# A transformer layer in float32: x staged in long runs, T1 behind half the chunks, twelve matmuls ahead of the first product, another order at the end

**Profile.** One profiled execution on the slowest core, in us unless ns is written; L12 is line 12 of the kernel. 1 busy time (PEld: TensorE's weight loads), 2 busy tenths in 40 slices (PEclk: granted clock), 3 DMA queues, 4 the chain that ended last, 5 costly groups with the idle time before them and its releaser, 6 DMA issues.

```text
span 1249.8 us, 15689 instructions; the slowest of 8 cores (1246.1 to 1249.8 us)
## 1 busy us (share of the span) xinstructions
PE 1232.3 (99%) x5738; PEld 997.3 (80%) x5738; DVE 695.6 (56%) x717; ACT 288.2 (23%) x436; POOL 493.3 (39%) x354
## 2 busy tenths in 40 slices
PE   7999999999999999999999999999999999999997
PEld 6887767888888777788888867688888876778886
DVE  5539566743535856654524767674534396565213
ACT  2120424311122133321112123332111202332110
POOL 6435033653343422363352523343454161334540
PEclk9899999999999999999999999999999999999999
DMA  8132132432543142241341204114333320113411
GB/s 242 44 92 68 50 109 79 117 119 69 142 128 101 35 129 73 68 136 68 116 154 68 102 34 135 68 69 142 127 101 101 121 82 7 62 68 113 157 68 68
DMA packets 29866, 119.68 MB, mean 96 GB/s; under 512 B 2528, under 2 KB 8928, under 8 KB 18784
## 3 DMA queue, kind: packets, MB, share of 16 engines
q1 hardware_dynamic: 29792, 118.68, 30.0%
HBM read 110.28 MB, written 8.39 MB: 95 GB/s over the span
## 4 chain that ended last, share of the span: by engine, by line
PE 94%; DVE 2%; DVEq 2%; issue 1%; POOL 0%; DMA 0%; ACT 0%; POOLq 0%; SPq 0%; ACTq 0%
PE psD L281 80%; PE psD L350 5%; PE psN L379 3%; PE psS L364 3%; PE psO L390 1%; PE psS L445 1%; PE psD L476 0%; PE psN L468 0%; POOL sumx L1104 0%; DVEq L571 0%; DVE xn L677 0%; DMA xn<-xin 0%; DVEq L581 0%; DVE tbuf L570 0%; DVE xn L669 0%
## 5 line engine op out<-in xcount | busy, mean ns | idle before, releaser
L281 PE MATMUL psD<-tbuf,wslot 128*128 128x256 f32 x2176 | 493.0, 382 | 2.5 <-DVE pbuf L558 1.1
L281 PEld LDWEIGHTS psD<-tbuf,wslot 128*128 128x128 f32 x2176 | 413.3, 191 | 74.8 <-issue 19.1
L1090 POOL TENSOR_TENSOR wslot<-wslot 128x512 f32<-128x512 f32 x84 | 117.3, 1397 | 689.7 <-DMA wslot<-w_all 689.7
L1092 POOL TENSOR_TENSOR wslot<-wslot 128x512 f32<-128x512 f32 x84 | 124.9, 1486 | 12.6 <-issue 0.9
L1096 POOL TENSOR_TENSOR wslot<-wslot 128x512 f32<-128x512 f32 x84 | 121.1, 1442 | 11.9
L1094 POOL TENSOR_TENSOR wslot<-wslot 128x512 f32<-128x512 f32 x84 | 124.3, 1480 | 0.0
L281 PE MATMUL psD<-xkr,wslot 128*128 128x256 f32 x512 | 116.0, 382 | 0.0
L281 PE MATMUL psD<-xry,wslot 128*128 128x256 f32 x512 | 115.3, 381 | 0.0
L281 PEld LDWEIGHTS psD<-xkr,wslot 128*128 128x128 f32 x512 | 96.0, 190 | 24.2 <-issue 11.8
L281 PE MATMUL psD<-qbuf,wslot 128*128 128x256 f32 x512 | 113.8, 379 | 0.0
L281 PE MATMUL psD<-kact,wslot 128*128 128x256 f32 x512 | 113.8, 379 | 0.0
(11 more groups left out here) (149 smaller groups left out, 1030.8 us busy)
## 6 DMA issues: line engine op xcount, KB each, us to landing
wslot<-w_all SPq DMA_DIRECT2D x86, 1024.0 KB, 7.5
xry<-xin SPq DMA_DIRECT2D x4, 2048.0 KB, 16.6
xn<-xin SPq DMA_DIRECT2D x3, 2048.0 KB, 17.4
yout<-xry SPq DMA_DIRECT2D x8, 512.0 KB, 11.3
yout<-xry SPq DMA_DIRECT2D x16, 256.0 KB, 10.2
wslot<-w_all SPq DMA_DIRECT2D x4, 512.0 KB, 8.0
xn<-xin SPq DMA_DIRECT2D x8, 136.0 KB, 3.9
xn<-xin SPq DMA_DIRECT2D x8, 128.0 KB, 6.0
```

What stands on the lines that cost most here:

```text
L281: mm = e.matmul(ps[:, 256 * i:256 * i + 256], slot[:, 512 * quad + 128 * c:512 * quad + 128 * c + 128], rhs[:, c, :], start=(first and i = ...
L1090: e.tensor_tensor(s1, a21, a22, op=ALU.add)
L1092: e.tensor_tensor(s2, s1, a11, op=ALU.subtract).then_inc(s_s12, 1)
```

**Old kernel.**

| what | before |
|---|---|
| median of 3 runs | 1250.74 us (1250.0 to 1291.78) |
| profiled execution, own time | 1251.3 us |
| profiled execution, span of the slowest core | 1249.8 us |
| spans of the 8 cores | 1246.1 to 1249.8 us |
| mean granted TensorE clock of the cores | 0.996 to 0.998 |
| TensorE matmul, busy | 1232.3 us (99%) |
| VectorE, ScalarE, GpSimd, busy | 56%, 23%, 39% |

**Computes.**

```python
x = L0_attn_x                                   # [4, 4096, 1024], float32
xn = _layernorm(x, axis=-1)
x = x + _L0_attn_ref(xn, wq, wk, wv, wo, q_norm_w, k_norm_w) \
      + _L0_ffn_ref(xn, W_r, W_k, W_v, mu_r, mu_k)
# attention: 16 heads of 64, 4 key/value heads, RMS-normed q and k, a slope by head,
#            each query sees itself and the 16 tokens before it
# ffn: r = sigmoid(xr @ W_r.T); k = square(relu(xk @ W_k.T)); out = r * (k @ W_v.T),
#      xr and xk mix each token with the one before it
```

**Patch.** The first tile's x comes in four transfers, two for each part, from an input that the host has laid out so that a partition's run of four chunks is contiguous; they land in `xry` and `xkr`, which are free at that time, and the centring writes from there into `xn`. The sum over the chunks of the first part goes from GpSimd to VectorE. In the second part VectorE centres and scales four chunks, makes T1, and then does the other four and T2. ScalarE runs one small Square ahead of the loads. TensorE runs twelve matmuls of 128 columns ahead of the first product; the halo's A11 and A12 products go to another PSUM tile and ahead of `p2`. In the last unit of the last tile `p3` goes ahead of `p4`; `p4` writes another PSUM tile and is multiplied and added on its own in two steps. The later tiles' x loads read the new layout.

```diff
     XSTAGE = [xry, xkr]
...
         for h, (lo, n) in enumerate(PARTS):
-            for ci in range(NCH):
-                e.dma_start(out=xnc(ci, lo, n), in_=xin3[:, ci, lo:lo + n]).then_inc(s_x0[h][ci], 16)
-                if h == 0 and ci == 0:
-                    e.dma_start(out=vec[:, :], in_=c_vec[:, :]).then_inc(s_vec, 16)
+            for i in range(2):
+                e.dma_start(out=XSTAGE[h][:, 4 * n * i:4 * n * i + 4 * n],
+                            in_=xin[:, NCH * lo + 4 * n * i:NCH * lo + 4 * n * i + 4 * n]).then_inc(s_x0[h][i], 16)
+            if h == 0:
+                e.dma_start(out=vec[:, :], in_=c_vec[:, :]).then_inc(s_vec, 16)
...
-        e.wait_ge(s_y, 96 * NT)
+        for i in range(2):
+            e.wait_ge(s_post, 10 * NT + i + 1)
+            e.dma_start(out=yout3[:, 6 + i, TILE * (NT - 1):TILE * (NT - 1) + 256],
+                        in_=xry3[:, 6 + i, 0:256]).then_inc(s_y, 16)
+        e.wait_ge(s_y, 96 * NT + 32)
...
+        def p4_last(tt, j):
+            e.wait_ge(s_mask, NSTEP * tt + NSTEP)
+            e.wait_ge(s_t, 4 * (5 * tt + PROD[j]) + 4)
+            t4 = tparts(tt, PROD[j])[3]
+            for i, pos in enumerate(LOADS[j]):
+                slot = wslots[(NLOAD * tt + pos) % 4]
+                for c in range(4):
+                    mm = e.matmul(psS[:, 512 * i:512 * i + 256],
+                                  slot[:, 512 * QA22 + 128 * c:512 * QA22 + 128 * c + 128], t4[:, c, :],
+                                  start=(c == 0), stop=(c == 3))
+                mm.then_inc(s_tail, 1)
...
+        for i in range(12):
+            e.matmul(psD[BANK["G3", 0, KQ][0]][:, 0:128], onesd[:, :], onesd[:, :], start=True, stop=True)
         front(0, KQ)
         for tt in range(NT):
             if tt == 0:
-                p2(tt, KQ)
                 slot = wslots[0]
-                e.wait_ge(s_bhd, 1)
+                e.wait_ge(s_xn, 2)
...
-                        e.matmul(psN[:, 0:HALO], slot[:, 512 * quad + 128 * c:512 * quad + 128 * c + 128],
+                        e.matmul(psS[:, 0:HALO], slot[:, 512 * quad + 128 * c:512 * quad + 128 * c + 128],
                                  rhs[:, c, :], start=(i == 0 and c == 0), stop=(i == 1 and c == 3))
+                p2(tt, KQ)
+                e.wait_ge(s_bhd, 1)
                 e.wait_ge(s_s12, 1)
...
-                p4(tt, j)
-                p3(tt, j)
+                if tt + 1 < NT or j != W1:
+                    p4(tt, j)
+                    p3(tt, j)
+                else:
+                    p3(tt, j)
+                    p4_last(tt, j)
...
+        x0, x1 = (v3(XSTAGE[h][:, 0:NCH * n], n) for h, (_, n) in enumerate(PARTS))
+        acc = v3(ksq[:, 0:2 * n0], n0)
+        e.wait_ge(s_x0[0][0], 16)
+        e.tensor_tensor(acc, x0[:, 0:2, :], x0[:, 2:4, :], op=ALU.add)
+        for i in range(2, 4):
+            e.wait_ge(s_x0[0][1], 16)
+            e.drain()
+            e.tensor_tensor(acc, acc, x0[:, 2 * i:2 * i + 2, :], op=ALU.add)
+        e.drain()
+        e.tensor_tensor(sumx[:, 0:n0], acc[:, 0], acc[:, 1], op=ALU.add).then_inc(s_sumx0, 1)
...
         ln_variance(1, PART_PS[0][1], 0, n0)
-        ln_centre(0, 4, PART_PS[0][0], 0, n0)
-        ln_centre(4, 8, PART_PS[0][0], 0, n0)
+        centre_first(0, 0, 4)
         ln_reciprocal(1, 0, n0)
         e.drain()
         ln_scale(0, 4, 0, n0).then_inc(s_xn, 1)
-        ln_variance(2, PART_PS[1][1], l1, TT)
-        ln_scale(4, 8, 0, n0).then_inc(s_xn, 1)
-        ln_centre(0, 8, PART_PS[1][0], l1, TT)
+        centre_first(0, 4, 8)
+        e.drain()
+        ln_scale(4, 8, 0, n0).then_inc(s_xn, 1)
+        ln_variance(2, PART_PS[1][1], l1, TT)
+        centre_first(1, 0, 4)
         e.drain()
         e.tensor_tensor(v3(bhd, HALO), ...).then_inc(s_bhd, 1)
         ln_reciprocal(2, l1, TT)
         e.drain()
-        ln_scale(0, 8, l1, TT)
+        ln_scale(0, 4, l1, TT)
         e.drain()
-        t12(0, XN)
+        e.tensor_tensor(t1, raw[:, 0:4, 256:512], raw[:, 0:4, 0:256], op=ALU.subtract).then_inc(s_t, 1)
+        centre_first(1, 4, 8)
+        e.drain()
+        ln_scale(4, 8, l1, TT)
+        e.drain()
+        e.tensor_tensor(t2, raw[:, 4:8, 256:512], t1, op=ALU.subtract).then_inc(s_t, 1)
         t3(0, XN)
         t4(0, XN)
...
+        for i in range(2):
+            st = 6 + i
+            e.wait_ge(s_tail, i + 1)
+            e.tensor_tensor(ct3[:, 2 + i, 0:256], psS[:, 512 * i:512 * i + 256], xkr3[:, st, 0:256], op=ALU.mult)
+            e.drain()
+            e.tensor_tensor(xry3[:, st, 0:256], xry3[:, st, 0:256], ct3[:, 2 + i, 0:256], op=ALU.add).then_inc(s_post, 1)
...
+        e.wait_ge(s_init, 1)
+        e.activation(qstd[:, 0:32], ones32[:, :], AF.Square)
```

More of the change, by code:

```diff
@@ L69, in build_program @@
     nc = bass.Bass("TRN2", target_bir_lowering=False, dynamic_dma_scratch_size=1024)
-    xin = nc.dram_tensor("xin", [D, CORE_T + HALO], F32, kind="ExternalInput").ap()
+    xin = nc.dram_tensor("xin", [128, NCH * (CORE_T + HALO)], F32, kind="ExternalInput").ap()
     yout = nc.dram_tensor("yout", [D, CORE_T], F32, kind="ExternalOutput").ap()
@@ L132, in tparts @@
         return t4[:, 0], t4[:, 1], t3, t4[:, 3]
+    XSTAGE = [xry, xkr]
     sqparts = [kact, tbufs[1]]
@@ L155, in build_program @@
     s_const, s_vec, s_init, s_x = sem("const"), sem("vec"), sem("init"), sem("x")
-    s_x0 = [[sem("x0h%dc%d" % (h, i)) for i in range(NCH)] for h in range(2)]
-    s_wa, s_sumx = sem("wa"), sem("sumx")
+    s_x0 = [[sem("x0h%dc%d" % (h, i)) for i in range(2)] for h in range(2)]
+    s_wa, s_sumx0, s_sumx1 = sem("wa"), sem("sumx0"), sem("sumx1")
     s_w = [sem("w0"), sem("w1"), sem("w2"), sem("w3")]
@@ L175, in build_program @@
     s_kact, s_r = sem("kact"), sem("r")
-    s_xres, s_post, s_y = sem("xres"), sem("post"), sem("y")
+    s_xres, s_post, s_y, s_tail = sem("xres"), sem("post"), sem("y"), sem("tail")
     PARTS = [(0, HALO + 256), (HALO + 256, 256)]
@@ L195, in load_w, with x_piece, x_tile @@
             e.dma_start(out=dst, in_=w_all[128 * pos:128 * pos + 128, :]).then_inc(s_w[n % 4], 16)
-        xin3 = xin.rearrange("(c p) t -> p c t", p=128)
+        def x_piece(lo, n):
+            return xin[:, NCH * lo:NCH * lo + NCH * n].rearrange("p (c t) -> p c t", t=n)
+        def x_tile(tt):
+            return x_piece(HALO + TILE * tt, TILE)
         yout3 = yout.rearrange("(c p) t -> p c t", p=128)
         for h, (lo, n) in enumerate(PARTS):
-            for ci in range(NCH):
-                e.dma_start(out=xnc(ci, lo, n), in_=xin3[:, ci, lo:lo + n]).then_inc(s_x0[h][ci], 16)
-                if h == 0 and ci == 0:
-                    e.dma_start(out=vec[:, :], in_=c_vec[:, :]).then_inc(s_vec, 16)
+            for i in range(2):
[3 more added lines that the diff above has]
+                e.dma_start(out=vec[:, :], in_=c_vec[:, :]).then_inc(s_vec, 16)
         for n in range(2):
@@ L216, in sync_program @@
             u = NU * tt
-            cols = slice(TILE * tt, TILE * tt + TILE)
             e.wait_ge(s_p3, u + KQ + 1)
@@ L234, in sync_program @@
                 e.wait_ge(s_halo, tt + 1)
-                e.dma_start(out=xn3[:, :, HALO:TT],
-                            in_=xin3[:, :, HALO + TILE * (tt + 1):HALO + TILE * (tt + 2)]).then_inc(s_x, 16)
+                e.dma_start(out=xn3[:, :, HALO:TT], in_=x_tile(tt + 1)).then_inc(s_x, 16)
             e.wait_ge(s_p3, u + F1 + 1)
@@ L245, in sync_program @@
             load_w(tt, 17)
-            e.dma_start(out=xry3, in_=xin3[:, :, HALO + TILE * tt:HALO + TILE * (tt + 1)]).then_inc(s_xres, 16)
+            if tt == 0:
+                for (lo, n), skip in zip(PARTS, (HALO, 0)):
+                    e.dma_start(out=xry3[:, :, lo + skip - HALO:lo + n - HALO],
+                                in_=x_piece(lo, n)[:, :, skip:n]).then_inc(s_xres, 8 * 2)
+            else:
+                e.dma_start(out=xry3, in_=x_tile(tt)).then_inc(s_xres, 16)
             e.wait_ge(s_p3, u + O0 + 1)
@@ L258, in sync_program @@
                 st = slice(4 + 2 * w, 6 + 2 * w)
+                first = 256 if tt + 1 == NT and w == 1 else 0
                 e.wait_ge(s_post, 10 * tt + 5 + 3 * w)
-                e.dma_start(out=yout3[:, st, cols], in_=xry3[:, st, :]).then_inc(s_y, 16)
+                e.dma_start(out=yout3[:, st, TILE * tt + first:TILE * tt + TILE],
+                            in_=xry3[:, st, first:TILE]).then_inc(s_y, 16)
                 st = slice(2 * w, 2 * w + 2)
@@ L410, in tensor_program @@
                          start=(ci == 0), stop=(ci == NCH - 1))
-            e.wait_ge(s_sumx, h + 1)
+            e.wait_ge((s_sumx0, s_sumx1)[h], 1)
             e.matmul(PART_PS[h][0], onesd[:, :], sumx[:, lo:lo + n], start=True, stop=True).then_inc(s_stat, 1)
+        for i in range(12):
+            e.matmul(psD[BANK["G3", 0, KQ][0]][:, 0:128], onesd[:, :], onesd[:, :], start=True, stop=True)
         front(0, KQ)
@@ L442, in tensor_program @@
             p6(tt, QM)
+            if tt == 0:
```

(49 more changed lines are left out.)

**Outcome.** New time over old: 0.9962, so close to no change.

The changed kernel takes 1245.83 us (median of 8 runs, lowest 1244.82) against 1250.73 us before (8 runs, lowest 1249.64); the ratio is 0.9962, 95% interval 0.9951 to 0.9973. That is 4.9 us less, within 2% of the time before, where 11 us had been forecast. In some executions of every kernel here one die ran at a lower clock and the time was far higher; the medians of 8 count these, while the ratios and the times given further down leave them out (there the changed kernel's median is 1245.25 us, of six executions).

A forecast was written before the change was run, and what follows sets the result against it. TensorE was taken to bound the kernel almost everywhere, with gains only at the two ends: start 3.7 + 2.7 - 1.3 + 2.4 = 7.5 us, end 3.5, together 11 us. Predicted 1239.5 us, range 1234.5 to 1244.5.

The forecast's parts named there:

- The mean product near 8.5, 3.7 us earlier: At the start: four long transfers and VectorE's sum in four wide adds bring the mean product from 12.22 to near 8.5.
- 2.7 us off VectorE's path to T1: At the start: half the late centring (2.27) and half the late scaling (3.25) come after T1, taking 2.7 us off.
- T2 gives back 1.3: At the start: T2 comes later behind T1, costing about 1.3 us, since the first product covers the rest.
- 2.4 of the 3.6 us of the clock: First product on differences: 6.9 us against 3.3 for the next; 2.4 us gained, averaging over keeping and losing the clock.
- 3.5 us at the end: Last unit: the swap removes a 1.12 us wait; two shorter steps and a smaller store save some 2.4 us more.
- Slower by a lost clock over five products: Reordered TensorE falls to the lower clock for five more products, 3.4 us each, ending near 1259 us; slower: chance 0.01.

**Why the prediction was wrong.**

The kernel gained 4.9 us, a ratio of 0.9962 (0.9951 to 0.9973), where 11 us were forecast. On the slowest core, whose span fell by 6.1 us in the profiled executions, the terms of the forecast came out like this (us gained):

| step | forecast | measured |
|---|---|---|
| the mean product (the layer norm's mean, from the sum over the chunks of x) starts earlier | 3.7 | -1.8 |
| from there to T1's end | 2.7 | 2.6 |
| from T1's end to the product that reads it | 0 | -0.5 |
| from that product to the fifth: T2 later (-1.3), clock (2.4) | 1.1 | 2.4 |
| tiles between | 0 | 0.8 |
| end | 3.5 | 2.6 |

The step that failed is the first: the mean product came 1.8 us later instead of 3.7 earlier. That term alone is 5.5 us off, the others together 0.6 the other way. The mean product stands in TensorE's order behind the variance products (the squares' sums), which start when the first piece of x is there and took 6.22 us, and TensorE works without a pause from there on: no wait for VectorE is left ahead of the product on T1. The second thing that the forecast put at nothing would have held the gain back anyway: between the second mean product and the product on T1 TensorE's own list takes 13.5 to 13.6 us, and the second mean product cannot start before GpSimd has summed the second part of x, which on the slowest core is at 16.8 us.

What the kernel did gain comes from the shorter end, 2.6 us by the traces of the slowest cores (with the old end alone put back the kernel took 1247.65 and 1248.62 us, where the changed kernel's median is 1245.25), and from the clock kept at the first product on differences (S1 with T1), 2.4 us on the slowest core up to the fifth product.

- "The mean product near 8.5, 3.7 us earlier": wrong. It came at 13.97 on the slowest core, where it had been at 12.22. Three things were left out. The four long transfers brought the last of the first part of x forward by only 0.6 us (first read at 9.11, before at 9.67), and VectorE's sum of it was ready at 11.21, only 0.9 ahead of GpSimd's. The first piece of x, now 544 KB, is first read at 4.9 to 5.1 us on one core of each pair of neighbours and at 6.7 to 7.3 on the other; in pieces of two chunks all eight cores had theirs by 4.8 us, and holding back later transfers changed nothing. That would fit a path that the neighbours share. "HBM Reference" of the Trainium skill says under "Specifications (TRN2)" that the two cores of a pair share the bandwidth of their memory. No run here let one core of a pair run alone, so the sharing itself is not shown. Then the variance products: they begin after a pause of 4.36 us and take 6.22 us for sixteen rows; they take 3.90 when sixteen small matmuls at the start, instead of four, keep TensorE busy until shortly before x lands, and the mean product then comes by 11.7 us on all cores.
- "2.7 us off VectorE's path to T1": right on the slowest core. From the mean product to T1's end it took 31.68 - 12.22 = 19.5 us before and 30.87 - 13.97 = 16.9 after; in the mean of the eight cores 19.1 and 17.3. But with the mean product earlier, TensorE is the one to wait for: with it brought to 11.7 us at the latest by sixteen matmuls at the start, T1 was ready by 29.7 us on all cores, the product that reads it started 0.8 to 1.7 us behind it, and the time stayed at 1245.55 us.
- "T2 gives back 1.3" and "2.4 of the 3.6 us of the clock": together 1.1 forecast. From the start of the first product on differences to the fifth it took 11.2 us before and 8.8 after on the slowest core, 2.4 less, a wait of 0.41 for T2 included; over the eight cores 10.0 and 8.9, 1.1 less. The mechanism is right: after the change seven of eight cores run these two products at the full clock, before none did. That the mean of the cores meets the forecast's 1.1 is luck: T2 gave back 0.35 us there, not 1.3. With the twelve matmuls alone taken out, four of eight cores run slowly in them or in the first weight product, so the twelve matter; the time without them is the same (ratio 0.9964, 0.995 to 0.9978). They take 2.7 us (18.48 to 21.15), mostly of a stretch in which TensorE would else wait for VectorE. "TensorE: Matmul & The Clock Gate" of the Trainium skill, Part 1, says that the array runs at half its clock until activity releases it. The traces agree in kind: with the twelve taken out and sixteen at the start, one core's first weight product took 5.38 us instead of 3.69, at a granted clock of 0.68, right after a wait of 2.43 us.
- "3.5 us at the end", of which 1.1 for a wait and 2.4 behind the last product: right in kind, 2.6 in size. The wait of 1.12 us is gone; TensorE ends 1.4 us sooner behind VectorE's last addition for it. Behind TensorE's end 1.2 us were gained: VectorE still has one of its old steps of 0.69 us and part of another on its list when TensorE ends at 1238.77, and then four of 0.4, not two, the last until 1241.51. Before the change, too, five steps of 0.69 stood there, not the three that were counted.
- Slower by a lost clock over five products: nothing of the kind was seen; one core lost it at one product.

With the twelve taken out and sixteen at the start, both chains are shorter, and six cores start the product right behind T1, between 28.0 and 30.1 us. On three cores the clock then fell at one product, and the ratio is 0.9954 (0.9937 to 0.9972), no different. What a kernel with a shorter list and the clock kept throughout would take was not tried. Nor was the new VectorE order taken out by itself; its 2.6 us are read from the trace alone.

**What to carry to other kernels.**

When an opening has two chains of nearly equal length, one through the vector engine and one through the matmul engine's fixed order, add up both before you price a cut in one: with the first part of x in pieces of two chunks T1 came 2.4 us earlier than in the changed kernel on the core that had set its end, the product that reads T1 started 0.2 us later, and the time was 1245.51 us in the one execution. Price a product by what stands ahead of it in its engine's order as well as by its data. Matmuls that only keep the clock cost least where the engine would otherwise wait: the twelve took 2.7 us, but without them the product behind them came only 0.8 us earlier. Count on all cores, since the slowest decides. A swap at the end that takes out a wait gave that wait whole; what it leaves behind the last product hangs on the list that the next engine still has.

**What was not expected of the hardware.**

- In six runs with first pieces of 544 KB one core of each pair of neighbours had its piece by 4.8 to 5.2 us and the other by 5.7 to 7.7, and the roles changed from run to run; with 272 KB pieces all eight had theirs by 4.8 us.
- The profile's column of granted clock shows 1.00 for the stretch in which the variance products run slowly. The length of a weight load tells the two apart: its median is 337 ns there and 190 where sixteen matmuls at the start came first, and before the change it is 337 at 31.8 to 38.7 us, where the granted clock shows 0.55. The rows of this line in the kernel after (least, median, most ns), and then in the one with sixteen matmuls at the start, both on core 3:

```profile
L439 PEld LDWEIGHTS psS<-kact,onesd x16: 190/337/338, 7.9 to 13.5; 128*128 128x128 f32 x16
```

```profile
L439 PEld LDWEIGHTS psS<-kact,onesd x16: 187/190/190, 8.0 to 11.3; 128*128 128x128 f32 x16
```
